# Weights ahead of images, a part of their signs by VectorE, and the second layer's averaging in pieces: a binary two-convolution block

## The chip, the cores and the metric

The kernel runs on the 8 cores of one Trainium2 chip. Each core has TensorE (PE, matrix products into PSUM), VectorE (DVE), ScalarE (ACT), GpSimd (POOL) and SyncE (SP, which here only issues transfers), each with an instruction stream of its own; they wait for one another through semaphores. Transfers that SP and ACT issue run on the core's 16 DMA engines. The metric is the device time in microseconds of the slowest core. The cores don't talk to each other.

## What is computed

A residual block of two binary 3x3 convolutions over 32 images of 256 channels and 28x28 pixels. Weights and inputs are reduced to their signs:

```python
def binarize_weight(w):
    beta = jnp.mean(w, axis=(1, 2, 3), keepdims=True)
    alpha = jnp.sqrt(jnp.sum((w - beta) ** 2, axis=(1, 2, 3), keepdims=True) / fsize)
    wn = (w - beta) / alpha
    ...
    return wb * alpha + beta        # wb is sign(wn)

a1 = binary_activation(x, alpha_a1, beta_a1)          # the sign of (x - beta) / alpha
out = batchnorm(conv3x3(a1, binarize_weight(w1)), g1, b1)
out = out + x
out = maxout(out, pos1, neg1)
x1 = out
a2 = binary_activation(out, alpha_a2, beta_a2)
out = batchnorm(conv3x3(a2, binarize_weight(w2)), g2, b2)
out = out + x1
out = maxout(out, pos2, neg2)
```

The batch norm takes mean and variance over all images, so the first convolution of every image ends before the first normalization begins.

## The kernel before

Each core computes the whole first convolution (256 output channels, in two halves of 128) for all 32 images, and of the second one the 32 output channels that it owns. The channels of its inputs are rotated so that its own come first; nothing is exchanged.

*Loading.* SP issues the first layer's weights first: 2 halves of output channels by `W1_PARTS` = 3 pieces of 768 floats a partition (`wraw`, L372), then images 0 to 2 (`load_x`, L362; there are `X_SLOTS` = 3 buffers), then the second layer's weights (`w2raw`, L376), masks and a table of ones (L377, L378), and then one image after another, each when the image three before it has been signed (`q_ready`). ACT issues the parameters, `c16` (an identity for PE's turns), `identb` and `c32` (constants that are used after the first convolution; L786 to L789). Transfers of one queue are taken in the order of their issue.

*Preparing the weights.* `weight_means` on DVE makes six statistics (`bn_stats`, L888) over 384 values each as the pieces land, aggregates them (L890) and writes the negated mean (L891), once for each half. ACT signs each half against its mean in three groups of taps, `GROUPS` = 3: group i holds the taps of kernel column i (`weight_signs`, L707). The taps of one output channel lie nine floats apart in `wraw`, so a group is read as 768 floats in steps of 36 bytes. DVE packs the two halves' signs into one number, lower + 2046 x upper (L1151), PE turns the packed group (`turn_weights`, L424: three groups of six 128x128 transposes, in order, all ahead of the first product) and ACT copies it to `w1c` (L802). ACT's order is: six weight signs, the sign of image 0 (`signs(0)`, L702), a root (L718), three copies, the sign of image 1. DVE then makes the coefficients of the maxout and averages the second layer's weights, which are loaded by then.

*The loop of the first convolution.* Image n goes through PE in three groups of twelve products (`products`, L558), one group to one double bank of PSUM. ACT takes the upper half out of the packed sum (`upper`, L738), DVE the lower one (`lower`, L972); DVE adds the groups (`add_group`, L980) and makes sums over the image two images back with a correction that PE spreads (`stat_spread`, L510; `statistics`, L987), and ACT squares that (`square`, L743). Group i of image n waits on PE until DVE has taken group i of image n-1. Every fourth image PE also sums channels (`channel_sums`, L496), which waits until group 1 of the image before is taken. In image 0 DVE works out position values (`position_values`, L924 to L936) from the first layer's means. For the second layer, ACT signs `w2raw` by groups (`weight_signs2`, L713) at the ends of the images in `SIGN2_AT` = (1, 2, 3), DVE reduces each group by taps one image later (L1184), takes the position values of layer 2 at the end of image 5, and PE turns the second weights in image 6 (`turn_weights2`).

*Behind it.* Coefficients of the normalization, the second convolution mixed with finishing the first, and the output. The change doesn't touch it, but for the two constants that it needs.

Line numbers, here and in the profile, are those of the kernel before:

Of the kernel before, what the change touches and what calls it, by code (L numbers as in the profile page):

```python
# [18 lines left out]
HALVES = CHANNELS // 128  # L19
# [28 lines left out]

SIGN2_AT = (1, 2, 3)

# [9 lines left out]

W1_PARTS = 3

# [19 lines left out]
def binary_resnet_block(nc, x, w1, w2, params, ident16, rows16, const32, out):  # L82
# [5 lines left out]
    with ctx:  # L88
# [269 lines left out]
        def _(sp):  # L358
# [11 lines left out]
            for o in range(HALVES):  # L370
                for c in range(W1_PARTS):
                    sp.dma_start(wraw[:, o, c * part:(c + 1) * part],  # L372
                                 w1[o * 128:(o + 1) * 128, c * part:(c + 1) * part]).then_inc(w1_loaded[o][c], 16)
            for k in range(X_SLOTS):
                load_x(k)
            sp.dma_start(w2raw, w2).then_inc(w2_loaded, 16)  # L376
            sp.dma_start(masks[:, :, :].rearrange("p a b -> p (a b)"), rows16[:, 128:128 + TILE].bitcast(fp16)).then_inc(masks_loaded, 16)  # L377
            sp.dma_start(place[:, :, 0, :], rows16[:, 128 + TILE:].bitcast(bf16).rearrange(  # L378
                "p (j m) -> p j m", j=QUAD)).then_inc(ones_loaded, 16)
            for k in range(X_SLOTS, IMAGES):  # L380

                sp.wait_ge(q_ready, k - X_SLOTS + 1)
                load_x(k)
# [33 lines left out]
        def _(pe):  # L417
# [20 lines left out]
            def turn_weights2(n):  # L438
                pe.wait_ge(wsign_ready, HALVES * GROUPS + GROUPS)

                pe.wait_ge(lower_ready, GROUPS * (n - 1) + 2)
                for h in range(HALVES):
                    for tap in range(TAPS):
                        at = (h * TAPS + tap) * OWN
                        last = nc.tensor.transpose(prod[:, 1, 1, :].bitcast(fp16)[:, at:at + OWN],
                                                   w2sgn[0:OWN, tap, 128 * h:128 * h + 128], ident[0:OWN, 0:OWN])
                last.then_inc(w2turned, 1)
# [245 lines left out]
        def _(act):  # L693
# [93 lines left out]
            act.dma_start(c16[:, :], ident16).then_inc(c16_loaded, 16)  # L787
            act.dma_start(identb[:, :], rows16[:, 0:128].bitcast(bf16)).then_inc(identb_loaded, 16)
            act.dma_start(c32[:, :], const32).then_inc(c32_loaded, 16)  # L789

            act.wait_ge(cleared, 1)
            nc.scalar.activation(unused, idle, ACT.Sqrt)
            for o in range(HALVES):
                act.wait_ge(wmean_ready, o + 1)
                for i in range(GROUPS):
                    weight_signs(o, i)
            act.wait_ge(sign_ready, 1)
            signs(0)
            take_root(0, root, t[0])
            for i in range(GROUPS):  # L800
                act.wait_ge(wturned, i + 1)
                nc.scalar.activation(w1c[:, GROUP_CHUNKS * i:GROUP_CHUNKS * (i + 1), :].rearrange("p c m -> p (c m)"),  # L802
                                     prod[:, i, 0, :].bitcast(fp16)[:, 0:GROUP_CHUNKS * 128],
                                     ACT.Copy).then_inc(w1_ready, 1)
# [68 lines left out]
        def _(dve):  # L873
# [9 lines left out]

            def weight_means(raw, mv, neg, loaded):
                for c in range(6):
                    if c % (6 // W1_PARTS) == 0:
                        dve.wait_ge(loaded[c // (6 // W1_PARTS)], 16)
                    last = nc.vector.bn_stats(wst[:, c, :], raw[:, c * 384:(c + 1) * 384])  # L888
                link(last)
                link(nc.vector.bn_aggr(mv, wst[:, :, :].rearrange("p a b -> p (a b)")))  # L890
                ts(neg, mv[:, 0:1], -1.0, None, ALU.mult).then_inc(wmean_ready, 1)  # L891

            def sign_coefficients():
# [250 lines left out]
            for o in range(HALVES):  # L1144
                weight_means(wraw[:, o, :], wmv[:, o, :], nbeta[:, o:o + 1], w1_loaded[o])
            copy(t[0], wmv[:, :, 1]).then_inc(var_ready, 1)
            for i in range(GROUPS):

                dve.wait_ge(wsign_ready, GROUPS + i + 1)
                taps = slice(i, TAPS, KERNEL)  # L1150
                stt(wpack[:, taps, :], wsgn[:, 1, taps, :], PACK, wsgn[:, 0, taps, :], ALU.mult,  # L1151
                    ALU.add).then_inc(wpack_ready, 1)
            dve.wait_ge(c16_loaded, 16)

            dve.wait_ge(root_ready, 1)
            maxout_coefficients()
            weight_means(w2raw, wmv2, nbeta2, [w2_loaded] * W1_PARTS)
            for n in range(IMAGES):
# [3 lines left out]
                if n:  # L1162
                    add_group(n - 1, 2, conv_ready)
                lower(n, 1)
                for k in halves_of(n)[1:2]:
                    statistics(k // 2, k % 2)
                add_group(n, 1, two_added)
                lower(n, 2)
                if n == 0:
                    dve.wait_ge(tap_split, 1)  # L1170
# [9 lines left out]
                if n - 1 in SIGN2_AT:  # L1180
                    i = SIGN2_AT.index(n - 1)
                    dve.wait_ge(wsign_ready, HALVES * GROUPS + i + 1)
                    taps = slice(i, TAPS, KERNEL)
# [293 lines left out]
```

## Time and profile before

| | us |
|---|---|
| median of 3 runs (range) | 438.72 (438.64 to 438.87) |
| the profiled execution's own time | 438.6 |
| its span (slowest core, core 3; all cores 433.6 to 436.8) | 436.8 |
| first product on PE | 24.35 |
| PE busy / DVE busy / ACT busy in the span | 366.1 / 394.5 / 349.4 |

The profile is one execution, told for the slowest core. A span runs from the first to the last instruction; the execution's time has 1.8 us around it. In a timeline each row is a start, a duration, the engine, a line, the operation with its tiles (written <- read) and shapes, and in brackets the idle time of the engine just before it with what ended that. The granted clock of PE is told as a share of full speed: 1.00 is 2.4 GHz, 0.50 is 1.2 GHz.

### The profile page before, as it was taken

The page shows a single profiled execution, that of the slowest core. Times are in us where ns is not written, and L with a number is a line of the kernel's source. Part 1 is how long each engine was busy: PE and PEld are TensorE (multiplying, and loading weights), DVE is VectorE, ACT ScalarE, POOL GpSimd, SP SyncE. Part 2 cuts the span into 40 slices and gives each one's busy share as a digit, 9 for nine tenths or more (in the row PEclk, how much of TensorE's full clock was granted, in tenths as well). Part 3 has the DMA queues.
Part 4 walks back from the last instruction along what each step waited for, and adds up shares of the span by engine and source line. Part 5 has one row for each costly group of instructions (what it writes and reads, how often), then busy time and mean ns, then how long its engine had stood idle before and what let it go on. Part 6 is the DMA issues. An engine that isn't in the chain of part 4 may idle for free. (4 is left out here: it accounts for less than half of the span.)

```text
span 436.8 us, 8402 instructions; the slowest of 8 cores (433.6 to 436.8 us)
## 1 busy us (share of the span) xinstructions
PE 366.1 (84%) x3233; PEld 188.2 (43%) x3233; DVE 394.5 (90%) x620; ACT 349.4 (80%) x463; POOL 157.9 (36%) x184
## 2 busy tenths in 40 slices
PE   0189899899999999999999624879989989898963
PEld 0045445455555554545545312234444444444431
DVE  4579989999999999999999987599999999999686
ACT  1898988789899998989977435889889899899055
POOL 7005730440400304006052404437566475565022
PEclk9999989999999999999999965589999999999968
DMA  7978232424334233232070023767867768650006
GB/s 207 341 199 289 83 140 75 147 75 148 94 129 149 95 127 136 91 144 75 2 221 2 1 31 83 248 186 223 251 186 231 216 173 257 210 164 21 2 37 257
DMA packets 19293, 62.75 MB, mean 144 GB/s; under 512 B 3206, under 2 KB 4022, under 8 KB 19126
## 3 DMA queue, kind: packets, MB, share of 16 engines
q1 hardware_dynamic: 18678, 61.92, 44.6%
q8 instruction: 25, 0.41, 0.4%
q10 hardware_dynamic: 576, 0.30, 0.3%
q14 instruction: 14, 0.11, 0.1%
HBM read 55.79 MB, written 3.21 MB: 135 GB/s over the span
## 5 line engine op out<-in xcount | busy, mean ns | idle before, releaser
L558 PE MATMUL prod<-q,w1t 128*128 128x392 f16 (+3 forms) x1152 | 199.2, 330 | 0.7 <-ACT w1t L802 0.7
L558 PEld LDWEIGHTS prod<-q,w1t 128*128 128x128 f16 x1152 | 109.7, 98 | 83.5 <-issue 12.4
L1366 POOL TENSOR_TENSOR late<-late,xs 128x784 f32<-128x784 f32 x32 | 61.3, 1914 | 72.7 <-DVE late L1068 72.7
L780 ACT ACTIVATE q<-late,small 128x784 f16<-128x784 f32 x64 | 66.4, 1037 | 15.5 <-DVE q L1081 7.2
L1068 DVE SCALAR_TENSOR_TENSOR late<-conv,small,prod 128x784 f32<-128x784 int16 x64 | 64.9, 1020 | 8.2 <-PE prod L510 8.1
L743 ACT ACTIVATE late<-late 128x784 f32<-128x784 f32 x64 | 54.7, 855 | 18.2 <-DVE late L987 17.6
L987 DVE SCALAR_TENSOR_TENSOR late<-term,small,conv 128x784 f32<-128x784 f32 x60 | 61.7, 1028 | 6.4 <-PE term L510 6.4
L782 ACT ACTIVATE w1t<-late,small 128x784 f16<-128x784 f32 x64 | 65.9, 1029 | 0.0
L980 DVE TENSOR_TENSOR conv<-conv,late 128x1568 int16<-128x1568 int16 x64 | 65.0, 1015 | 0.1
L972 DVE SCALAR_TENSOR_TENSOR late<-late,prod 128x784 int16<-128x784 int16 x64 | 61.7, 964 | 2.9 <-ACT late L738 2.7
L738 ACT ACTIVATE late<-prod 128x784 int16<-128x784 f32 x64 | 52.5, 820 | 10.8 <-PE prod L558 10.6
L1281 POOL TENSOR_TENSOR vert<-sums 128x420 f16<-128x420 f16 x8 | 7.2, 906 | 144.4 <-ACT sums L762 144.4
L702 ACT ACTIVATE q<-xs,small 128x1568 f16<-128x1568 f32 x32 | 54.0, 1689 | 0.0
L573 PE MATMUL prod<-xs,c 128*128 128x392 f32 x96 | 44.2, 589 | 9.7 <-DVE late L1068 9.0
L602 PE MATMUL prod<-q,w2t 128*32 128x378 f16 (+3 forms) x792 | 37.7, 327 | 1.5 <-DVE conv L1096 1.5
L1081 DVE TENSOR_TENSOR q<-q,w1t 128x1568 f16<-128x1568 f16 x32 | 37.0, 1155 | 0.5 <-ACT w1t L782 0.5
L972 DVE SCALAR_TENSOR_TENSOR conv<-conv,prod 128x784 int16<-128x784 int16 x32 | 30.9, 966 | 0.3 <-ACT conv L738 0.3
L738 ACT ACTIVATE conv<-prod 128x784 int16<-128x784 f32 x32 | 26.1, 815 | 5.8 <-PE prod L558 5.3
L573 PEld LDWEIGHTS prod<-xs,c 128*128 128x128 f32 x96 | 18.7, 217 | 27.5 <-DVE late L1068 16.6
L510 PE MATMUL prod<-box,place 64*128 64x392 f16 x132 | 23.7, 369 | 7.8 <-DVE late L1068 4.0
L602 PEld LDWEIGHTS prod<-q,w2t 128*32 128x32 f16 x792 | 19.1, 96 | 14.7 <-issue 3.3
L510 PEld LDWEIGHTS prod<-box,place 64*128 64x128 bf16 x132 | 6.1, 95 | 35.4 <-issue 19.4
(222 smaller groups left out, 384.0 us busy)
## 6 DMA issues: line engine op xcount, KB each, us to landing
xs<-x SPq DMA_DIRECT2D x32, 784.0 KB, 4.4
xs<-x SPq DMA_DIRECT2D x64, 392.0 KB, 4.8
conv<-late SPq DMA_DIRECT2D x32, 98.0 KB, 4.3
out<-conv SPq DMA_DIRECT2D x8, 392.0 KB, 2.8
conv<-w SPq DMA_DIRECT2D x6, 384.0 KB, 9.0
conv<-w SPq DMA_DIRECT2D x1, 1152.0 KB, 18.6
c<-const ACTq DMA_DIRECT2D x1, 192.0 KB, 10.9
box<-rows SPq DMA_DIRECT2D x2, 85.8 KB
```

Source lines behind the costliest of these rows:

```text
L558: last = nc.tensor.matmul(prod[:, i, r, 0:TILE].rearrange(rc, c=SIDE)[:, part[0], part[1]], w1c[:, GROUP_CHUNKS * i + c, :], window(n, h, ...
L573: nc.tensor.matmul(prod[:, 1, r, 0:TILE], ident32, xs[:, m % X_SLOTS, 1, TILE * r:TILE * r + TILE], start=True, stop=False)
L602: last = nc.tensor.matmul(z2_bank(g, r)[OWN * j:OWN * j + OWN, 0:TILE].rearrange(rc, c=SIDE)[:, part[0], part[1]], w2t[:, h, tap, :], wind ...
L738: nc.scalar.activation(to.rearrange("p (r c) -> p r c", r=2), prod[:, i, :, 0:TILE], ACT.Copy, scale=1.0 / PACK).then_inc(upper_ready, 1)
L743: nc.scalar.activation(z[:, o, :], z[:, o, :], ACT.Square, accum_out=zsq[:, o, n:n + 1]).then_inc(squared, 1)
L780: nc.scalar.activation(inner(m)[:, o, :, :], late[:, slot, o, :].rearrange(rc, c=SIDE), ACT.Sign, bias=bias_sign[:, o:o + 1], scale=scale_ ...
L782: last = nc.scalar.activation(other_sign[:, m % 2, o * PIX:(o + 1) * PIX], late[:, slot, o, :], ACT.Sign, bias=bias_sign[:, o:o + 1], scal ...
L972: stt(to.rearrange("p (r c) -> p r c", r=2), up.rearrange("p (r c) -> p r c", r=2), -PACK, prod[:, i, :, 0:TILE], ALU.mult, ALU.add).then_ ...
L980: tt(whole, whole, hl[:, n % 2, i - 1, :, :].rearrange("p o f -> p (o f)"), ALU.add).then_inc(ready, 1)
L987: stt(z[:, o, :].rearrange("p (r c) -> p r c", r=2), stat_bank(n)[:, :, 0:TILE], boxval[:, o:o + 1], conv[:, n, o, :].rearrange("p (r c) - ...
L1068: stt(late[:, slot, o, :].rearrange("p (r c) -> p r c", r=2), conv[:, m, o, :].rearrange("p (r c) -> p r c", r=2), scale[:, o:o + 1], prod ...
L1366: tt(late[:, slot, 0, :], late[:, slot, 0, :], xs[:, m % X_SLOTS, 0, :], ALU.add).then_inc(x_added, 1)
```

## The change

The first layer's weights come in two pieces a half, not three. SP waits until the first piece of the upper half has landed before it issues images 0 to 2; then it waits until image 0 is signed, issues image 3, and only then the second layer's weights, `identb` and `c32` (which leave ACT's queue), the masks and the ones. Of the upper half's three groups, DVE signs groups 0 and 2 itself, from `wraw`, with a comparison "greater than the mean" and a fused "less than the mean, minus that"; the result is the negated sign, so the packing factor is negated too. ACT signs the three groups of the lower half and group 1 of the upper one, and takes its root ahead of the third copy. The second layer's six statistics leave the stretch ahead of the loop and lie in image 1, two at a time, between DVE's other steps; the second layer's signs, and the reductions behind them, come one image later.

```diff
--- before.py
+++ after.py
@@ -46,7 +46,9 @@
 
 TURN2 = 6
 
-SIGN2_AT = (1, 2, 3)
+MEANS2_AT = 1
+
+SIGN2_AT = (2, 3, 4)
 
 ON_PE = [5, 6, 7]
 
@@ -58,7 +60,11 @@
 
 LAG = 2
 
-W1_PARTS = 3
+W1_PARTS = 2
+
+BY_VECTOR = (0, 2)
+
+SIGNS_BY_SCALAR = GROUPS + GROUPS - len(BY_VECTOR)
 
 
 G1, B1, POS1, NEG1 = 0, 2, 4, 6
@@ -371,13 +377,18 @@
                 for c in range(W1_PARTS):
                     sp.dma_start(wraw[:, o, c * part:(c + 1) * part],
                                  w1[o * 128:(o + 1) * 128, c * part:(c + 1) * part]).then_inc(w1_loaded[o][c], 16)
+            sp.wait_ge(w1_loaded[HALVES - 1][0], 16)
             for k in range(X_SLOTS):
                 load_x(k)
+            sp.wait_ge(q_ready, 1)
+            load_x(X_SLOTS)
             sp.dma_start(w2raw, w2).then_inc(w2_loaded, 16)
+            sp.dma_start(identb[:, :], rows16[:, 0:128].bitcast(bf16)).then_inc(identb_loaded, 16)
+            sp.dma_start(c32[:, :], const32).then_inc(c32_loaded, 16)
             sp.dma_start(masks[:, :, :].rearrange("p a b -> p (a b)"), rows16[:, 128:128 + TILE].bitcast(fp16)).then_inc(masks_loaded, 16)
             sp.dma_start(place[:, :, 0, :], rows16[:, 128 + TILE:].bitcast(bf16).rearrange(
                 "p (j m) -> p j m", j=QUAD)).then_inc(ones_loaded, 16)
-            for k in range(X_SLOTS, IMAGES):
+            for k in range(X_SLOTS + 1, IMAGES):
 
                 sp.wait_ge(q_ready, k - X_SLOTS + 1)
                 load_x(k)
@@ -436,7 +447,7 @@
                 last.then_inc(tap_done, 1)
 
             def turn_weights2(n):
-                pe.wait_ge(wsign_ready, HALVES * GROUPS + GROUPS)
+                pe.wait_ge(wsign_ready, SIGNS_BY_SCALAR + GROUPS)
 
                 pe.wait_ge(lower_ready, GROUPS * (n - 1) + 2)
                 for h in range(HALVES):
@@ -785,19 +796,19 @@
 
             act.dma_start(prm[:, :], params).then_inc(prm_loaded, 16)
             act.dma_start(c16[:, :], ident16).then_inc(c16_loaded, 16)
-            act.dma_start(identb[:, :], rows16[:, 0:128].bitcast(bf16)).then_inc(identb_loaded, 16)
-            act.dma_start(c32[:, :], const32).then_inc(c32_loaded, 16)
 
             act.wait_ge(cleared, 1)
             nc.scalar.activation(unused, idle, ACT.Sqrt)
             for o in range(HALVES):
                 act.wait_ge(wmean_ready, o + 1)
                 for i in range(GROUPS):
-                    weight_signs(o, i)
+                    if o == 0 or i not in BY_VECTOR:
+                        weight_signs(o, i)
             act.wait_ge(sign_ready, 1)
             signs(0)
-            take_root(0, root, t[0])
             for i in range(GROUPS):
+                if i == GROUPS - 1:
+                    take_root(0, root, t[0])
                 act.wait_ge(wturned, i + 1)
                 nc.scalar.activation(w1c[:, GROUP_CHUNKS * i:GROUP_CHUNKS * (i + 1), :].rearrange("p c m -> p (c m)"),
                                      prod[:, i, 0, :].bitcast(fp16)[:, 0:GROUP_CHUNKS * 128],
@@ -881,14 +892,22 @@
                 ins.then_inc(small_step, 1)
                 dve.wait_ge(small_step, steps[0])
 
-            def weight_means(raw, mv, neg, loaded):
-                for c in range(6):
-                    if c % (6 // W1_PARTS) == 0:
-                        dve.wait_ge(loaded[c // (6 // W1_PARTS)], 16)
+            def weight_stats(raw, chunks):
+                for c in chunks:
                     last = nc.vector.bn_stats(wst[:, c, :], raw[:, c * 384:(c + 1) * 384])
+                return last
+
+            def weight_means(last, mv, neg):
                 link(last)
                 link(nc.vector.bn_aggr(mv, wst[:, :, :].rearrange("p a b -> p (a b)")))
                 ts(neg, mv[:, 0:1], -1.0, None, ALU.mult).then_inc(wmean_ready, 1)
+
+            def weight_signs_by_vector(i):
+
+                taps, mean = slice(i, TAPS, KERNEL), wmv[:, 1, 0:1]
+                raw = wraw[:, 1, :].rearrange("p (i k) -> p k i", k=TAPS)[:, taps, :]
+                link(ts(wpack[:, taps, :], raw, mean, None, ALU.is_gt))
+                link(stt(wsgn[:, 1, taps, :], raw, mean, wpack[:, taps, :], ALU.is_lt, ALU.subtract))
 
             def sign_coefficients():
                 a = prm[:, ALPHA:ALPHA + 2]
@@ -1142,30 +1161,42 @@
             dve.wait_ge(prm_loaded, 16)
             sign_coefficients()
             for o in range(HALVES):
-                weight_means(wraw[:, o, :], wmv[:, o, :], nbeta[:, o:o + 1], w1_loaded[o])
+                for c in range(W1_PARTS):
+                    dve.wait_ge(w1_loaded[o][c], 16)
+                    last = weight_stats(wraw[:, o, :], range(6 // W1_PARTS * c, 6 // W1_PARTS * (c + 1)))
+                weight_means(last, wmv[:, o, :], nbeta[:, o:o + 1])
             copy(t[0], wmv[:, :, 1]).then_inc(var_ready, 1)
             for i in range(GROUPS):
-
-                dve.wait_ge(wsign_ready, GROUPS + i + 1)
+                if i in BY_VECTOR:
+                    weight_signs_by_vector(i)
+                    dve.wait_ge(wsign_ready, i + 1)
+                else:
+                    dve.wait_ge(wsign_ready, GROUPS + 1)
                 taps = slice(i, TAPS, KERNEL)
-                stt(wpack[:, taps, :], wsgn[:, 1, taps, :], PACK, wsgn[:, 0, taps, :], ALU.mult,
-                    ALU.add).then_inc(wpack_ready, 1)
+                stt(wpack[:, taps, :], wsgn[:, 1, taps, :], -PACK if i in BY_VECTOR else PACK, wsgn[:, 0, taps, :],
+                    ALU.mult, ALU.add).then_inc(wpack_ready, 1)
             dve.wait_ge(c16_loaded, 16)
 
             dve.wait_ge(root_ready, 1)
             maxout_coefficients()
-            weight_means(w2raw, wmv2, nbeta2, [w2_loaded] * W1_PARTS)
             for n in range(IMAGES):
                 for k in halves_of(n)[0:1]:
                     statistics(k // 2, k % 2)
                 lower(n, 0)
                 if n:
                     add_group(n - 1, 2, conv_ready)
+                if n == MEANS2_AT:
+                    dve.wait_ge(w2_loaded, 16)
+                    weight_stats(w2raw, (0, 1))
                 lower(n, 1)
                 for k in halves_of(n)[1:2]:
                     statistics(k // 2, k % 2)
                 add_group(n, 1, two_added)
+                if n == MEANS2_AT:
+                    weight_stats(w2raw, (2, 3))
                 lower(n, 2)
+                if n == MEANS2_AT:
+                    weight_means(weight_stats(w2raw, (4, 5)), wmv2, nbeta2)
                 if n == 0:
                     dve.wait_ge(tap_split, 1)
                     copy(tapsum[:, 1, :], tap_upper[:, :])
@@ -1179,7 +1210,7 @@
                     copy(t[0][:, 0:1], wmv2[:, 1:2]).then_inc(var_ready, 1)
                 if n - 1 in SIGN2_AT:
                     i = SIGN2_AT.index(n - 1)
-                    dve.wait_ge(wsign_ready, HALVES * GROUPS + i + 1)
+                    dve.wait_ge(wsign_ready, SIGNS_BY_SCALAR + i + 1)
                     taps = slice(i, TAPS, KERNEL)
                     nc.vector.tensor_reduce(tapsum2[:, taps], w2sgn[:, taps, :], axis=AX.X, op=ALU.add)
                 if n == QUAD + 1:
```

## Rows read from the trace of the kernel before

**Rows 1.** The page, part 1: busy us (share of the span) xinstructions, by engine.
```profile
PE 366.1 (84%) x3233; PEld 188.2 (43%) x3233; DVE 394.5 (90%) x620; ACT 349.4 (80%) x463; POOL 157.9 (36%) x184
```

**Rows 2.** Windows: stretch, length; busy PE, PEld, DVE, ACT, POOL; clock, DMA, GB/s.
```profile
42.00:60.00 18.00, 15.95 (x98) 8.13 (x98) 16.28 (x24) 15.91 (x22) 10.29 (x35) 0.91 0.32 114
100.00:150.00 50.00, 49.57 (x321) 27.02 (x319) 48.27 (x70) 45.64 (x71) 9.41 (x12) 1.00 0.36 123
```

**Rows 3.** Timeline of DVE ahead of the loop; the last row is core 5's.
```profile
15.46 1.02 DVE L888 BATCH_NORM_STATS2 wst<-conv 128x6 f32<-128x384 f32 x2 [0.61 <-DMA conv<-w]
...
16.93 0.16 DVE L1146 COPY small<-small 128x2 f32<-128x2 f32 x1
...
21.86 0.96 DVE L1151 SCALAR_TENSOR_TENSOR conv<-conv 128x768 f16<-128x768 bf16 x1 [0.60 <-ACT conv L707]
...
7.62 2.85 DVE L888 BATCH_NORM_STATS2 wst<-conv 128x6 f32<-128x384 f32 x6
```

**Rows 4.** Timeline of ACT: the signs of the upper half.
```profile
17.05 4.78 ACT L707 ACTIVATE conv<-conv,small 128x768 bf16<-128x768 f32 x3 [1.62 <-DVE small L891]
```

**Rows 5.** Timeline of PE: the last turn, the first products.
```profile
22.88 0.82 PE L424 MATMUL prod<-c,conv 128*128 128x128 f16 x6 [0.74 <-DVE conv L1151]
24.35 7.81 PE L558 MATMUL prod<-q,w1t 128*128 128x392 f16 x36 [0.65 <-ACT w1t L802]
```

**Rows 6.** Transfers: weights; image 0; thirteen images; ACT's queue from 5 to 25 us.
```profile
DMA to landing us min/median/max: 3.9/9.0/12.2
...
DMA to landing us min/median/max: 13.6/13.6/13.6
...
DMA to landing us min/median/max: 4.3/6.0/16.6
...
q10 hardware_dynamic: 361, 0.26, 6.1%
```

**Rows 7.** Groups by shape: line, operation, tiles, shapes, count | busy us, mean ns.
```profile
L1087 DVE TENSOR_SCALAR conv<-conv,small 128x784 f32<-128x784 f32 x8 | 4.9, 619 | 0.0
L999 DVE TENSOR_REDUCE small<-conv 128x4 f32<-128x112 int16 x1 | 0.3, 335 | 0.0
L998 DVE TENSOR_REDUCE small<-conv 128x4 f32<-128x112 int16 x1 | 0.3, 272 | 0.0
...
L780 ACT ACTIVATE q<-late,small 128x784 f16<-128x784 f32 x64 | 66.4, 1037 | 15.5 <-DVE q L1081 7.2 <-issue 6.5 <-DVE late L1068 1.7
L707 ACT ACTIVATE conv<-conv,small 128x768 bf16<-128x768 f32 x6 | 9.6, 1656 | 8.2 <-DVE small L891 8.2
```

**Rows 8.** Timeline of DVE: averaging the second weights, and the first step behind it.
```profile
25.38 2.85 DVE L888 BATCH_NORM_STATS2 wst<-conv 128x6 f32<-128x384 f32 x6
...
29.12 0.97 DVE L972 SCALAR_TENSOR_TENSOR conv<-conv,prod 128x784 int16<-128x784 int16 x1 [0.35 <-ACT conv L738]
```

**Rows 9.** Timeline of DVE in images 3 and 4.
```profile
53.53 0.97 DVE L972 SCALAR_TENSOR_TENSOR late<-late,prod 128x784 int16<-128x784 int16 x1 [0.16 <-ACT late L738]
...
57.14 0.95 DVE L1184 TENSOR_REDUCE small<-conv 128x3 f32<-128x768 f16 x1
59.64 1.03 DVE L987 SCALAR_TENSOR_TENSOR late<-term,small,conv 128x784 f32<-128x784 f32 x1 [1.55 <-PE term L510]
```

**Rows 10.** PE's timeline; the window of the clock; core 6's products at the same place.
```profile
54.65 1.21 PE L496 MATMUL prod<-q,c 128*32 128x480 f16 x16 [2.05 <-DVE late L972]
55.79 3.54 PE L558 MATMUL prod<-q,w1t 128*128 128x392 f16 x12
...
85.69 0.99 PE L496 MATMUL prod<-q,c 128*32 128x480 f16 x16 [1.08 <-DVE late L972]
...
112.08 0.99 PE L496 MATMUL prod<-q,c 128*32 128x480 f16 x16
...
56.00:57.00 1.00, 1.00 (x4) 0.43 (x3) 1.00 (x2) 1.00 (x3) 0.00 (x0) 0.50 0.41 169
...
53.19 2.15 PE L558 MATMUL prod<-q,w1t 128*128 128x392 f16 x12
```

## The prediction

> **What bounds the kernel now.** I read the page first: in the slowest core's 436.8 us VectorE (DVE) is busy 90%, TensorE (PE) 84%, ScalarE (ACT) 80% of the time [rows 1]. Shares over stages of different kinds say little, so the stretches come next. From 24.35 us on the first convolution runs, and in its steady part (100 to 150 us) PE is busy 49.57 and VectorE 48.27 of 50 us: two engines tied together, neither with room. In its first part (42 to 60 us) PE falls to 15.95 of 18 us and the granted clock to 0.91 [rows 2]. The change touches the 24 us ahead of that stage and VectorE's work in its first images, so two questions decide: when does the first product start, and who waits in the first images.
>
> *The start.* VectorE's timeline shows its last wait for weights ending at 15.46 us; two statistics, the aggregation and the negation follow, and a small copy starts at 16.93 (ends 17.09); the last packing of signs ends at 22.82 [rows 3]. ScalarE signs the upper half in three pieces, 17.05 to 21.83, then image 0, and copies the turned weights [rows 4]. PE turns the last piece at 22.88 (0.82 us) and starts its products at 24.35 [rows 5]. So the chain is: last weights, mean, three signs, image sign, copy.
>
> *The first images.* The second layer's averaging (six statistics from 25.38, to 28.77 in all) fills a stretch in which VectorE has nothing else to do: its next work, at 29.12, still waits 0.35 us for ScalarE, so it was free at 28.77 [rows 8]. After that VectorE falls behind: it works on position values and packed products, the longest idle that its row then shows is 0.16 us, and only the operation at 59.64 waits for PE again, 1.55 us, so from 58.09 [rows 9]. PE is the one that waits: 2.05 us at the channel sums of image 4, after which the granted clock is 0.50 (1.2 GHz) at 56 to 57 us; it waits 1.08 at the channel sums of image 8, and at those of image 12 no more [rows 10]. So from 34 to about 86 us VectorE sets the pace, and whatever is put into it there PE waits for.
>
> **The change, part by part.**
>
> *Weights ahead of the images.* They are there already: the same queue issues six pieces first, the last of which lands 12.2 us after its issue (VectorE's wait for it ends at 15.46 [rows 3]), and image 0, issued behind them, takes 13.6 [rows 6]. What leaves the way is what ScalarE's queue carried: two constants. That queue's packets from 5 us on took 6.1% of 20 us, 1.22 us of every transfer engine [rows 6]. So the last weights land 1.2 us earlier, at about 14.2. Bounds: nothing gained, if the transfer engines that end last are not those held up; or, at the best, weights so early that VectorE's statistics are the limit: they begin at 7.62 on core 5 [rows 3], twelve of 0.475 (2.85 for six [rows 8]) and two closings of 0.5 make 14.3 us, against 17.0 on core 3 now.
>
> *Halves in two parts, not three.* After the last landing three statistics are left, not two: +0.48. Averages end at 17.01 - 1.2 + 0.48 = 16.3 and the copy at 16.4.
>
> *Signs by VectorE.* Pieces 0 and 2 of the upper half cost a comparison and a fused compare-and-subtract, both over 768 floats that lie 36 bytes apart. No row shows that form on VectorE. Contiguous, a tensor_scalar of 784 floats takes 0.62 us [rows 7] and a two-input operation of 768 halfwords 0.96 [rows 3]. The nearest strided rows are two reductions of 112 elements, 272 ns along rows and 335 ns along columns: 63 ns, or 0.56 ns an element, so 0.43 us for 768 [rows 7]. The two-input one then takes 1.39; the one-input one I put at 0.62 plus half of that, 0.85. ScalarE's own row bounds it above: 1.66 for this view, 1.04 for 784 contiguous floats [rows 7]. So a piece is 0.85 + 1.39 + 0.06 for two waits = 2.30 us, between 1.64 and 3.38. VectorE's order is sign 0, pack 0, pack 1, sign 2, pack 2: 16.4 + 2.30 + 0.96 + 0.89 + 2.30 + 0.96 = 23.8 (now 22.82). PE turns all three pieces before any product: + 0.06 + 0.82 = 24.7, against 24.35. **Start: +0.3 us**, bounds -1.0 (cheap signs) and +2.5 (dear ones), and 16.3 - 14.3 = 2.0 lower with the best load. ScalarE's two signs saved (3.2 us) are worth nothing: image sign and first two copies are done before PE has its third piece, also with the root put ahead of the third copy (0.19 us, behind a wait that lasts longer).
>
> The Trainium skill ("SBUF — State Buffer", Door 1) says that reads want two hits on each 16-byte line, which 36-byte steps never give. This speaks against the change; at the ratio of ScalarE's row (1.6) the two-input signs would take 1.53 and the sum would be 0.3 us more, still inside the dear rival below.
>
> *The images later.* SP's wait for the third of four pieces puts image 0's issue at about 12.5 (a last quarter of the load ahead of 14.2); the median image load of the first thirteen takes 6.0 us [rows 6], so image 0 lands near 18.5 and its sign ends at 20.2, just ahead of the first copy and over three ahead of the last turn. Nothing is lost until it lands after 21.5. Behind SP's second wait (image 0 signed) now stand image 3, the second weights, four constants: landed by about 29 us, used at 40 and later; images from 4 on queue behind them, as they do now. Cost nothing; if the second weights came after 40, VectorE would stand with the next product behind it, microsecond for microsecond.
>
> *The averaging in image 1.* The same 3.39 us (25.38 to 28.77) now lie between VectorE's products of image 1. Its cover is gone: it stands in the stretch where VectorE sets the pace. Up to the channel sums of image 4, 2.5 us show (one of three tap reductions, 0.95 long [rows 9] and about 0.9 from start to start, moves behind them); by those of image 8 all 3.39, less the 0.16 of idle. The tap reductions, one image later each, cost VectorE nothing in sum; ScalarE's three second-layer signs (the strided form, 1.66 each) move with them, and the last now precedes image 5's work, where it may hold VectorE for 0 to 0.65: I take 0.2. **Loop: +3.4 us.** Bounds: 1.7 if VectorE's 1.55 and 0.16 of idle take all they can; 4.8 if the longer stalls bring a second half-clock stretch (on core 6 the twelve products after the same stall take 2.15 us, on core 3 at the lower clock 3.54, 1.4 more) [rows 10]. After image 8 PE sets the pace, so nothing is given back.
>
> *Sum.* Start +0.3, loop +3.4: 3.7 us. The profiled execution took 438.6 us (span 436.8 and 1.8 around it), 0.1 below the median 438.72. So 442.3 and, on the median, 442.4.
>
> **Rivals.**
>
> *Cheap start* (signs at contiguous prices, or the load quick): start -1.0 to -3.0 (both), so 439.1 to 441.1. For it: the dear strided row is ScalarE's, and the reductions are short. Against: the two reductions differ in nothing but the step, and in the load nothing but the two constants stood beside the weights. The Trainium skill ("VectorE: DVE Perf Modes", what auto-detection checks) lets a one-source operation in SBUF with equal outermost dimensions yield two elements a cycle; with it the comparison is 0.62 even here, and the sum 0.5 us less than my price makes it.
>
> *Dear start or second half clock*: start +2.5, or the loop 1.4 more: 443.8 to 446.0.
>
> *The averaging is absorbed* (the other side). Place: images 1 to 8; price: the 3.4 us fall away, if what looks like VectorE's pace is PE's and ScalarE's chain, to which VectorE's statistics of the spread wait anyway (1.55 us at 59.64). Then 439.0 with my start; it is faster than before from the point where the start gains over 0.9 us, which needs signs at the contiguous prices: 437.7. Against it: VectorE's row without a gap for 24 us.
>
> *The change does not do what it says*: the images were behind the weights already, so the load part may be worth nothing: +1.2, 443.6, within the range.
>
> **How the numbers follow.** Forecast 442.4, chance 0.47 (441.2 to 443.8). Cheap start 0.22, dear 0.17, absorbed 0.14, of which 0.11 is faster. A measurement of this kernel can tell about 0.2% (0.9 us) from no change. Faster 0.11; within it 0.10 (0.03 of the absorbed case, 0.07 of the cheap start's lower end); slower 0.79. The range 439.0 to 445.3 leaves out most of the absorbed case below and the far end of the dear one above, about 0.2 together.
>
> **What would show it.** VectorE's last wait for weights ending at 14.2, its two sign forms at 0.85 and 1.39 us, PE's first product at 24.7; PE's wait at the channel sums of image 4 beginning after smaller waits in images 2 and 3, the sums starting 2.8 us later than 54.65; those of image 8 3.7 us later than 85.69; the same spacing from there on. Wrong would make it: sign forms under 0.7 and 1.0, VectorE idle in 40 to 57 us, or an image or the second weights that VectorE or ScalarE waits for.

## The result and the profile after

| | before | after |
|---|---|---|
| median (range), us | 438.68 (437.83 to 438.87) | 443.50 (443.08 to 443.74) |
| ratio, 95% interval | | 1.0109 (1.0095 to 1.0123) |
| profiled execution / its longest span | 438.6 / 436.8 (core 3) | 443.52 / 441.7 (core 0) |
| first product on PE, mean of eight cores (range) | 23.56 (22.71 to 24.35) | 24.29 (23.23 to 25.02) |
| channel sums of image 4 / of image 8, behind the first product, mean | 30.1 / 61.0 | 33.4 / 65.4 |
| last product of the loop, behind the first, mean | 220.8 | 225.2 |
| from there to the end, mean | 190.9 | 190.3 |

The last four rows are read from PE's timelines of the eight cores; a product is timed at its start, and the end is the mean of the eight spans. The change is 4.8 us slower; 442.4 was forecast (439.0 to 445.3). On the slowest cores 0.65 of it lies in the start (25.00 against 24.35 in [rows 5]) and 4.7 in the loop; in the mean of eight cores 0.7 and 4.4.

Timeline of DVE after, core 0, ahead of the loop (compare [rows 3]):

```profile
6.08 2.82 DVE L914 TENSOR_SCALAR small<-prm 128x2 f32<-128x2 f32 x1 [5.12 <-DMA prm<-params]
...
9.41 2.85 DVE L897 BATCH_NORM_STATS2 wst<-conv 128x6 f32<-128x384 f32 x6
...
12.72 2.85 DVE L897 BATCH_NORM_STATS2 wst<-conv 128x6 f32<-128x384 f32 x6
...
16.02 0.16 DVE L1168 COPY small<-small 128x2 f32<-128x2 f32 x1
16.09 1.12 DVE L909 TENSOR_SCALAR conv<-conv,small 128x768 f16<-128x768 f32 x1
17.25 1.58 DVE L910 SCALAR_TENSOR_TENSOR conv<-conv,small 128x768 bf16<-128x768 f32 x1
18.86 1.83 DVE L1176 SCALAR_TENSOR_TENSOR conv<-conv 128x768 f16<-128x768 bf16 x2
20.61 1.12 DVE L909 TENSOR_SCALAR conv<-conv,small 128x768 f16<-128x768 f32 x1
...
23.37 0.96 DVE L1176 SCALAR_TENSOR_TENSOR conv<-conv 128x768 f16<-128x768 bf16 x1
```

No statistic waits for a weight any more. VectorE begins its statistics at 9.41: the parameters landed at 6.08, and an operation on two of them took 2.82 us. From there it works without a gap to the end of the last packing at 24.33. Timelines of ACT and of PE after (compare [rows 4, 5]):

```profile
12.84 6.33 ACT L718 ACTIVATE conv<-conv,small 128x768 bf16<-128x768 f32 x4 [9.68 <-DVE small L903]
19.07 1.68 ACT L713 ACTIVATE q<-xs,small 128x1568 f16<-128x1568 f32 x1
...
25.25 0.81 ACT L813 ACTIVATE w1t<-prod 128x768 f16<-128x768 f16 x1 [2.74 <-PE prod L435]
```

```profile
24.39 0.82 PE L435 MATMUL prod<-c,conv 128*128 128x128 f16 x6 [2.82 <-DVE conv L1176]
25.00 8.06 PE L569 MATMUL prod<-q,w1t 128*128 128x392 f16 x36
...
58.79 0.99 PE L507 MATMUL prod<-q,c 128*32 128x480 f16 x16 [2.29 <-DVE late L991]
59.72 3.80 PE L569 MATMUL prod<-q,w1t 128*128 128x392 f16 x12
...
91.08 0.99 PE L507 MATMUL prod<-q,c 128*32 128x480 f16 x16 [1.08 <-DVE late L991]
...
117.45 0.99 PE L507 MATMUL prod<-q,c 128*32 128x480 f16 x16
```

PE and ACT both wait for VectorE's second signed piece: PE waits 2.82 us for the packing, ACT 2.74 for what PE turns out of it. In the loop the channel sums of image 4 start, behind a wait, at 58.79 (54.65 in [rows 10]), those of image 8 at 91.08 (85.69); from there the delay stays. There is still one stretch at half clock behind the first of them (3.80 for twelve products; 3.54 in [rows 10]). DVE in the first images:

```profile
29.93 0.97 DVE L991 SCALAR_TENSOR_TENSOR conv<-conv,prod 128x784 int16<-128x784 int16 x1 [3.83 <-ACT conv L749]
...
41.32 1.01 DVE L897 BATCH_NORM_STATS2 wst<-conv 128x6 f32<-128x384 f32 x2
...
44.13 1.01 DVE L897 BATCH_NORM_STATS2 wst<-conv 128x6 f32<-128x384 f32 x2
...
45.93 1.01 DVE L897 BATCH_NORM_STATS2 wst<-conv 128x6 f32<-128x384 f32 x2
...
55.38 0.97 DVE L991 SCALAR_TENSOR_TENSOR conv<-conv,prod 128x784 int16<-128x784 int16 x1 [0.53 <-ACT conv L749]
57.67 0.97 DVE L991 SCALAR_TENSOR_TENSOR late<-late,prod 128x784 int16<-128x784 int16 x1 [0.44 <-ACT late L749]
```

It stands idle for 3.83 us where the averaging was [rows 8], and does the averaging in image 1, between steps that show no idle time ahead of them. From 35 to 55 us its timeline shows no wait at all.

### The profile page after: what moved, and what is told of

It reads as the page before. It is cut to its first block and busy times, and to the rows that moved or that the text cites. A ratio compares the mean times of both kernels' runs of the same rounds, so it can differ in the third digit from the quotient of the medians.

```text
span 441.7 us, 8404 instructions; the slowest of 8 cores (438.1 to 441.7 us)
## 1 busy us (share of the span) xinstructions
PE 365.5 (83%) x3233; PEld 188.2 (43%) x3233; DVE 402.4 (91%) x624; ACT 346.1 (78%) x461; POOL 157.6 (36%) x184
## 5 line engine op out<-in xcount | busy, mean ns | idle before, releaser
L754 ACT ACTIVATE late<-late 128x784 f32<-128x784 f32 x64 | 54.6, 853 | 22.8 <-DVE late L1006 22.2
L584 PE MATMUL prod<-xs,c 128*128 128x392 f32 x96 | 42.4, 569 | 9.7 <-DVE late L1087 9.0
L613 PEld LDWEIGHTS prod<-q,w2t 128*32 128x32 f16 x792 | 19.1, 96 | 14.6 <-issue 3.3
L435 PE MATMUL prod<-c,conv 128*128 128x128 f16 x18 | 2.4, 307 | 22.8 <-DVE conv L1176 22.8
```

The costliest lines, as they stand in the source:

```text
L584: nc.tensor.matmul(prod[:, 1, r, 0:TILE], ident32, xs[:, m % X_SLOTS, 1, TILE * r:TILE * r + TILE], start=True, stop=False)
L613: last = nc.tensor.matmul(z2_bank(g, r)[OWN * j:OWN * j + OWN, 0:TILE].rearrange(rc, c=SIDE)[:, part[0], part[1]], w2t[:, h, tap, :], wind ...
L754: nc.scalar.activation(z[:, o, :], z[:, o, :], ACT.Square, accum_out=zsq[:, o, n:n + 1]).then_inc(squared, 1)
```

## The experiments

The first runs test two theories. Theory 1: the loop's part is the averaging without cover, the start's part VectorE's signs. Theory 2: the averaging is absorbed by idle time, and the start or a late load makes the time. Each ratio below is to the kernel before, run beside it.

**The loop alone and the start alone.** The first kernel is the kernel before with the averaging in image 1 and the second layer's signs an image later; the second is the changed kernel with both put back, and the second weights issued behind images 0 to 2.

```diff
 # loop alone, in the kernel before
-SIGN2_AT = (1, 2, 3)
+SIGN2_AT = (2, 3, 4)
-            weight_means(w2raw, wmv2, nbeta2, [w2_loaded] * W1_PARTS)
+                if n == MEANS2_AT: ...     # in three pieces, as in the change
 # start alone, in the changed kernel: the same lines the other way, and
+            sp.dma_start(w2raw, w2).then_inc(w2_loaded, 16)
             sp.wait_ge(q_ready, 1)
             load_x(X_SLOTS)
-            sp.dma_start(w2raw, w2).then_inc(w2_loaded, 16)
```

> The kernel before with one part of the change alone: the second layer's averaging in image 1 and its signs one image later. Theory 1 (the loss is the loop's: 3.4 us of averaging put where VectorE sets the pace, and about 1 us more for ScalarE's signs moved into images with less room): 438.7 + 4.5 = 443.2, with the channel sums of image 8 about 4.7 us later after the first product than the 61.3 of before. Theory 2 (the loop absorbs it, and the loss is the start's, the dear signs on VectorE): 438.7 to 439.7.

> The changed kernel with the averaging ahead of the loop again (second weights issued behind images 0 to 2, signs of the second layer at images 1 to 3): all that is left is the start. Theory 1: the first product on the slowest core about 25.0 (before 24.35), the loop as before: 438.7 + 0.6 = 439.3. Theory 2: 443.

Loop alone: 443.05, ratio 1.0104 (1.0078 to 1.0129), so 4.6 us. Start alone: 439.04, ratio 1.0016 (1.0007 to 1.0026), 0.7 us. Together that is 5.3 against 4.8 measured, equal within these intervals. So the split of theory 1 holds, and theory 2's absorbed averaging is out. What in the start costs the 0.7 is not told apart by these two runs.

**Only the signs of the second layer an image later.**

```diff
-SIGN2_AT = (1, 2, 3)
+SIGN2_AT = (2, 3, 4)
```

> The kernel before with nothing changed but the second layer's signs (and reductions) one image later, at images 2 to 4; the averaging stays ahead of the loop. Theory 1: ScalarE's sign of 1.7 us then precedes image 3's and image 5's work, where it has less room: 438.7 + 0.5, between 0 and 1.2. Rival (the shift costs nothing by itself; what the loop loses beyond 3.4 us comes from the averaging holding up ScalarE): 438.7.

438.88, ratio 1.0020 (1.0007 to 1.0033): 0.9 us (0.3 to 1.4), though VectorE does nothing more. The last product is in the mean 221.8 behind the first (220.8 before, 224.9 in the loop alone), so the shift is 1.0 of the loop's 4.1 there and the averaging 3.1; by the two ratios the averaging is 3.7. The channel sums of image 4 come 30.3 behind the first product, as before (30.1), those of image 8 62.1 (61.0). Timeline of DVE, core 3 of this kernel:

```profile
50.92 0.97 DVE L972 SCALAR_TENSOR_TENSOR conv<-conv,prod 128x784 int16<-128x784 int16 x1 [0.52 <-ACT conv L738]
...
53.21 0.97 DVE L972 SCALAR_TENSOR_TENSOR late<-late,prod 128x784 int16<-128x784 int16 x1 [0.43 <-ACT late L738]
...
73.35 0.95 DVE L1184 TENSOR_REDUCE small<-conv 128x3 f32<-128x768 f16 x1
```

One of the three reductions left the stretch ahead of image 4's sums and freed 0.95 us there, and VectorE waits 0.52 and 0.43 for ScalarE instead, whose strided sign (1.67) comes just ahead; the last reduction now comes at 73.35, ahead of image 8's sums. That it is this exchange is read from these rows and from the sums; the 0.9 is measured.

**Who signs.** All six groups by ScalarE (the packings then wait for its count), or VectorE one and ScalarE two of the upper half:

```diff
-BY_VECTOR = (0, 2)
+BY_VECTOR = ()          # second kernel: (0,)
```

> The changed kernel with all six first-layer groups signed by ScalarE. Theory 1: the averages end as in the changed kernel (16.1 on the slowest core), three ScalarE signs, one image sign and a copy follow in 7.3 us, so products start at 23.4 and not 25.0: 443.5 - 1.6 = 441.9. Rival (VectorE's signs are no slower than ScalarE's, as its part runs beside it): 443.5 or more.

> The changed kernel with VectorE signing one of the three groups of the upper half instead of two, ScalarE the other two; nothing else is touched. Theory (on the slowest core VectorE is what ends the start: two times 2.73 us of signs and three times 0.96 of packing, while ScalarE stands idle for 2.74 ahead of its first copy): the last group is packed 2 us earlier, first product 1.2 to 1.8 us earlier (23.2 to 23.8 for 25.0 on the cores that begin late), 441.7 to 442.4 us. Rival (the averages' end alone sets the start): first product as now, 443.5; or ScalarE's later copies and image signs take it back: 443 or more.

Both theories missed. All by ScalarE: 447.33, ratio 1.0210 (1.0192 to 1.0228); one group: 445.64, ratio 1.0167 (1.0144 to 1.0191). With all signs on ScalarE the start already missed: the first product comes at 24.1 in the mean, 0.2 earlier than in the changed kernel and not 1.6. With one group the start did what was expected: first product at 22.2 in the mean, 2.1 earlier. Both numbers lie in the range of their rivals, whose reason for the one-group kernel was ScalarE's later work. What the two kernels share is a loop that became longer, by a late load. Timeline of ACT, core 3, of the one-group kernel, and of SP there:

```profile
31.49 0.19 ACT L843 ACTIVATE tap_upper<-term 128x9 int16<-128x9 f32 x1
38.49 1.70 ACT L713 ACTIVATE q<-xs,small 128x1568 f16<-128x1568 f32 x1 [6.81 <-DMA xs<-x]
```

```profile
22.62 0.43 SPq L385 DMA_DIRECT2D conv<-w  x1
23.10 0.43 SPq L386 DMA_DIRECT2D identb<-rows  x1
23.57 1.97 SPq L387 DMA_DIRECT2D c<-const  x1
25.58 0.61 SPq L388 DMA_DIRECT2D masks<-rows  x1
26.23 0.52 SPq L389 DMA_DIRECT2D place<-rows  x1
26.80 21.83 SPq L368 DMA_DIRECT2D xs<-x  x6
```

Image 4 is issued at 26.80, behind the second weights and four constants, and lands 11.7 us later, when ScalarE has waited 6.81 us; with all signs on ScalarE the same row shows 4.72. The cores of the one-group kernel show that this wait is the loss: on the four where ScalarE waits 5.36 to 6.81 us for image 4, the last product comes 229.2 to 230.1 behind the first; on the four where it waits 1.52 to 2.87, 225.5 to 225.9, close to the changed kernel's 225.2. ScalarE has the same signs on all eight. In the changed kernel that image lands just in time: its sign starts at 34.43 without a wait on core 0; on two cores it waits 1.40 and 1.00 us, and on three others image 5's waits 0.32 to 0.75.

**Image 4 ahead of that block**, in the one-group kernel and in the changed kernel:

```diff
-            sp.wait_ge(q_ready, 1)
-            load_x(X_SLOTS)
+            for k in (X_SLOTS, X_SLOTS + 1):
+                sp.wait_ge(q_ready, k - X_SLOTS + 1)
+                load_x(k)
             sp.dma_start(w2raw, w2).then_inc(w2_loaded, 16)
```

> The kernel with one group signed by VectorE, in which the start was 2 us earlier and the time 2 us later, with one move more: image 4 is issued ahead of the second layer's weights and the four constants (on the sign of image 1), not behind them. Theory (that image's load, 6.81 us late for its sign, ate the start's gain): no wait ahead of image 4's sign, first product near 23.0 on the slowest cores, last product 225 us behind it as in the changed kernel, 441.3 to 442.2 us. Rival (ScalarE, with one sign more in the start, is what lost the time): 444.5 to 446.

> The changed kernel with that same move alone. Theory (in the changed kernel image 4 lands 0.3 us ahead of its sign, so its place in the queue costs nothing yet): 443.0 to 443.7 us, channel sums of image 8 still 65 to 66 us behind the first product. Rival (part of the loop's 4.7 us is that late load, on the cores where it lands after 34.4): 441.5 to 442.5, channel sums of image 8 at 63 to 64.

Both theories missed: 445.54, ratio 1.0172 (1.0156 to 1.0187), and 447.77, ratio 1.0220 (1.0205 to 1.0235). The first number lies in its rival's range, but not for the rival's reason: image 4 is in time now, and image 5, next behind the block, is late. ACT of the second kernel, core 3:

```profile
34.40 1.71 ACT L714 ACTIVATE q<-xs,small 128x1568 f16<-128x1568 f32 x1
...
43.90 1.70 ACT L714 ACTIVATE q<-xs,small 128x1568 f16<-128x1568 f32 x1 [6.54 <-DMA xs<-x]
```

On the four cores of this kernel where image 5 waits 6.07 to 7.34 us, the last product comes 228.5 to 230.1 behind the first; on the four with 2.57 to 3.86, 225.6 to 226.6. So the block of 1.6 MB costs whichever image comes next behind it, if that image is wanted too soon: it landed 12.9 us behind the block's first issue in the changed kernel (21.15 to 34.1, core 0), 15.9 in the one-group kernel (22.62 to 38.5, core 3). In the changed kernel ScalarE's wait for VectorE (2.74) puts off the first signs of the loop and so gives the image time; that a faster start alone closes this gap is what the one-group kernel shows.

**Why VectorE starts late.** Three kernels: the operations on the parameters between the halves' statistics; GpSimd's zeroing only behind them; and SP's wait ahead of the images taken out.

```diff
 # 1
-            sign_coefficients()
             for o in range(HALVES):
+                if o == 1:
+                    dve.wait_ge(prm_loaded, 16)
+                    sign_coefficients()
 # 2
+            pool.wait_ge(sign_ready, 1)
             for s in range(Q_SLOTS):
 # 3
-            sp.wait_ge(w1_loaded[HALVES - 1][0], 16)
```

> The changed kernel with the five small operations on the parameters (lines 914 to 918) moved from ahead of the first statistics of the weights to between the two halves'. Theory (the start is late because VectorE stands at these operations until 7.6 to 9.4 us, while the first weights land near 6 and the last near 12): first statistics at 6 us, the copy that ends the averages at 14.3 (16.02 now), first product 1.3 to 2.0 earlier on the cores that began at 9.2 to 9.4, the loop as long as in the changed kernel, 441.5 to 442.3 us. Rival (the weights' landing, or ScalarE's strided signs, set the start anyway): first product as now, near 24.9 on the slowest, 443.5.

> The changed kernel, but GpSimd begins zeroing the four padded planes and the strip only once the sign's coefficients are there; VectorE's order is untouched. If the zeroing is what stretches VectorE's first operation on the parameters (2.82 us on core 0): that operation takes 0.2 us wherever the parameters land, the statistics start 0.7 us behind the parameters, 5.9 to 9.4 by core, and the time is 0 to 1 us lower than the changed kernel's (the cores where the parameters land at 8.7 stay late), 442.5 to 443.5. Rival (the duration that the trace shows is only a late landing of the parameters): the statistics start at 7.6 to 9.4 as now.

> The changed kernel without the wait of SP's queue ahead of the images (three images of 1.2 MB in the queues together with the weights). If that wait is what brings the weights early (last at 12.1 us): the last weights land 1 to 2 us later, at 13 to 14, VectorE waits for them, first product up to 1.5 later, 443.5 to 445. Rival (the two constants that left ScalarE's queue did it, as the prediction has it, or it costs nothing since the statistics start late): the weights land by 12.3, 443.2 to 443.7, with images landing 1 to 2 us earlier.

Nothing of this moves the time: 443.17, ratio 1.0106 (1.0089 to 1.0122); 443.36, 1.0109 (1.0091 to 1.0126); 443.45, 1.0114 (1.0095 to 1.0132). But the traces tell who did what. GpSimd's zeroing in the changed kernel (core 0):

```profile
0.73 7.93 POOL L1400 MEMSET q<- 128x902 f32 x10 [0.29 <-POOLq L1501]
```

With the zeroing put off (core 3), GpSimd and DVE:

```profile
8.89 7.92 POOL L1401 MEMSET q<- 128x902 f32 x10 [8.45 <-DVE small L918]
```

```profile
8.00 0.17 DVE L914 TENSOR_SCALAR small<-prm 128x2 f32<-128x2 f32 x1 [7.04 <-DMA prm<-params]
...
8.74 1.47 DVE L897 BATCH_NORM_STATS2 wst<-conv 128x6 f32<-128x384 f32 x3
...
16.03 1.02 DVE L1168 COPY small<-small 128x2 f32<-128x2 f32 x1
```

The operation takes 0.17 us on all eight cores, wherever the parameters land, and the small copy that had taken 0.16 now takes 1.02, beside the zeroing that has moved there. The strided comparison behind it takes 1.74 there (1.12 without the zeroing). So it was the zeroing that stretched the operation, and putting it off moves the loss to the copy and the comparison: the first product comes at 24.40 in the mean, not earlier than 24.29. The Trainium skill ("SBUF — State Buffer", Who interferes with whom) names copies and tensor_scalar as operations that can need a port pair shared with GpSimd and then wait for its whole instruction; these rows agree in which operations are stretched. The 2.82 us in the changed kernel are longer than one piece of the zeroing (0.79).

With the operations moved, the statistics start at 4.7 to 7.4, but wait 0.21 to 3.02 us for the second quarter of the weights, and the first product is only 0.2 earlier in the mean (24.09), not 1.3 to 2.0: there the load itself is next. Without SP's wait (an image is 784 KB, not the 1.2 MB of the expectation) the last weights land 1.0 later in the mean of eight cores (13.5 against 12.5; 14.6 before), and VectorE waits for them again on five cores: 14.19 on core 3, [0.22 <-DMA conv<-w]. Issue to landing of the four pieces, first in the changed kernel (core 0), then without the wait (core 7):

```profile
DMA to landing us min/median/max: 4.1/8.1/10.0
```

```profile
DMA to landing us min/median/max: 6.6/10.0/12.3
```

**A version out of what helped.** One group signed by VectorE, its operations on the parameters between the halves, the averaging and the second signs where they were before, the second weights between images 1 and 2 and the constants behind image 4, so that the block is split and its large part lies where no image is wanted (the edits shown before are left out):

```diff
-            for k in range(X_SLOTS):
-                load_x(k)
-            sp.wait_ge(q_ready, 1)
-            load_x(X_SLOTS)
-            sp.dma_start(w2raw, w2).then_inc(w2_loaded, 16)
+            load_x(0)
+            load_x(1)
+            sp.dma_start(w2raw, w2).then_inc(w2_loaded, 16)
+            load_x(2)
+            for k in (X_SLOTS, X_SLOTS + 1):
+                sp.wait_ge(q_ready, k - X_SLOTS + 1)
+                load_x(k)
```

> A version out of the parts that helped: the weights ahead of the images, the parameters' operations between the halves' statistics, VectorE signs one group only (ScalarE the other two), the second layer's weights loaded between images 1 and 2 and averaged in one run ahead of the loop as before, its signs in images 1 to 3 as before, and the four small constants behind image 4. Theory: averages end at 14.3, the last group is packed at 19.7 to 20.7 instead of 22.82 in the kernel before, first product 20.5 to 22 (24.35 before), the second averaging is done by 25 and hidden in VectorE's 3.83 us of idleness ahead of its first work in the loop, the loop as long as before: 435.5 to 437.5 us. Rival (image 4 or the second weights land late as in the run with all signs on ScalarE, and the gain is lost again): 438 to 440.

437.52, ratio 0.9983 (0.9975 to 0.9992): 0.7 us faster than before, small but clear of the interval. The last product is in the mean 221.3 behind the first (220.8 before), with ScalarE signing two groups of the upper half here too; so its extra sign is not what lengthened the loop of the one-group kernel. On core 3, its slowest, PE's first product comes at 22.89 (24.35 on the slowest core before); VectorE's averaging ends at 28.9 and is itself the last to be ready:

```profile
23.64 0.16 DVE L924 TENSOR_TENSOR small<-prm 128x2 f32<-128x2 f32 x1 [1.60 <-ACT small L731]
...
25.53 2.86 DVE L899 BATCH_NORM_STATS2 wst<-conv 128x6 f32<-128x384 f32 x6
...
28.85 0.96 DVE L993 SCALAR_TENSOR_TENSOR conv<-conv,prod 128x784 int16<-128x784 int16 x1
```

Hence the next, with half of it in that idle time, and two loads moved as its expectation says:

```diff
+            dve.wait_ge(w2_loaded, 16)
+            weight_stats(w2raw, range(3))
             dve.wait_ge(root_ready, 1)
             maxout_coefficients()
-            dve.wait_ge(w2_loaded, 16)
-            weight_means(weight_stats(w2raw, range(6)), wmv2, nbeta2)
+            weight_means(weight_stats(w2raw, range(3, 6)), wmv2, nbeta2)
```

> The version above with three moves: the second layer's weights directly behind image 0 (they landed at up to 25.5 us there), half of their averaging ahead of VectorE's wait for the root, where it stood idle for 1.6 us, and the four small constants behind image 5, whose sign had waited 1.67 us for its load. Theory: VectorE's first work in the loop 0.7 us earlier (28.85 there on the slowest core), image 5's sign without a wait, 436.5 to 437.2 us. Rival (the loop's pace is set by VectorE's total, and both idle times are made up for later): 437.5 as before it; or image 1's later landing costs 0.3: 437.8.

437.09, ratio 0.9979 (0.9967 to 0.9991), 1.3% under the changed kernel (0.9979 / 1.0109). Its interval overlaps that of the version above, so the last step by itself is not shown to help. The first product is at 21.5 in the mean, 2.1 earlier than before, and the last 220.5 behind it (220.8 before). The mean span falls by 2.3 us (435.3 to 433.0), the time by 0.9: it goes by the slowest core, and on that one (core 5) the last product is 222.7 behind the first.

## Why the prediction was nearly right

*Weights' load, predicted to end at 14.2 and to set the averages: failed.* It ends at 12.5 in the mean, 2.1 earlier than before, and at 13.4 on the latest core (15.4 before). With SP's wait out it is 1.1 earlier than before, where the prediction put 1.2 for the two constants; but that kernel also loads in four pieces for six and issues the second weights later, and no run takes the constants alone. SP's wait, to which the prediction gave nothing, brings another 1.0. And it is not the load that sets the averages: on core 0 VectorE starts at 9.41 for another reason. So the copy that closes the averages starts at 16.02 and ends at 16.18 (16.4 put), close by accident.

*Signs by VectorE: mis-sized.* They take 1.12 and 1.58 us for 0.85 and 1.39. The fused form takes 0.62 more than the contiguous 0.96 it was worked out from, just what ScalarE's step costs (1.66 against 1.04, [rows 7]), and 0.55 more than the two-input row over floats (1.03, [rows 9]); the 0.96 has 16-bit inputs, so the 0.62 mixes the step with the type. The one-input form takes 0.50 more than the contiguous 0.62; the half share put there was a guess. A piece is 2.77 with its start of packing behind it, not 2.30, so two pieces cost 0.9 more. The Trainium skill's rule on 16-byte lines ("SBUF — State Buffer", Door 1), taken at ScalarE's ratio, had given 1.53 for the second form; 1.58 agrees better than the price taken. By its two elements a cycle for the comparison ("VectorE: DVE Perf Modes", What auto-detection actually checks) the prediction had 0.62; the strided form took 1.12, so that price did not come.

*Start: +0.3 put, +0.65 on the slowest core, +0.7 by the start alone.* The two errors above go against each other: the signs begin 0.3 earlier than put and take 0.9 longer. That ScalarE's saved signs are worth nothing held: it waits 2.74 us. What the prediction didn't ask is whether two groups are too many: one gives 2.1 us.

*Images later, cost nothing: no cost is seen, but the slack is nearly gone, and the reason failed.* "Behind SP's second wait ... images from 4 on queue behind them, as they do now" took the present slack for granted. In the kernel before it was not so: the second weights are issued at 6.48, seventeen microseconds ahead of image 3 (SP's timeline):

```profile
6.48 0.65 SPq L376 DMA_DIRECT2D conv<-w  x1
...
23.44 38.69 SPq L362 DMA_DIRECT2D xs<-x  x9
```

In the changed kernel the block lands by 31.8 on core 0 (21.15 to 23.28 at issue, 8.5 to 8.9 each), not by 29, and image 4 at 34.1 for its sign at 34.43. The slack is 0.3 us there and gone on five cores. The two that wait longest for image 4 (1.40 and 1.00 us) still have their last product 225.0 and 224.7 behind the first, no later than the mean. But the four runs above, in which that queue shifts against the signs, are 2.5 to 4.9 us slower than the changed kernel by their ratios. The landing of image 4 against its sign should have been worked out like the others.

*Averaging in image 1, 3.4 less 0.16: held.* 3.1 by the traces, 3.7 by the times of the two runs; no idle time of VectorE took it up, and the absorbed case is out.

*The second signs an image later, 0.2: mis-sized.* 0.9 to 1.0. It was looked for at image 5 alone; the reduction's own freed time, counted as 0.9 gained up to image 4 (+2.5 there), was lost to ScalarE in the same place: image 4's sums are 3.3 later in the mean, image 8's 4.4 (3.4 put).

*Change does not do what it says* (443.6, near the measured time): out as a cause, since the weights do come earlier and the averages end at 16.18 for 17.09 on the slowest cores. *No second half-clock stretch* came. Of the profiled executions, 4.9 us apart where 3.7 was summed, 0.35 is missing in the start and 1.3 in the loop; 0.4 came back behind it (190.9 us on core 0, 191.3 on core 3 before).

## What to carry to other kernels

Work moved into a loop costs about its length where its engine sets the pace, but a small step moved between two engines can cost too: ask which wait fills the slot that it leaves. A block of transfers ahead of a stream of images is paid by the image that comes next behind it, so work out each landing against its use, and again after every gain ahead of it. Where a load is made earlier, look for what else the first consumer waits for before counting the gain.

## What was not expected of the hardware

VectorE's tensor_scalar on two floats a partition takes 0.17 us by itself and, in the changed kernel, up to 2.82 beside GpSimd's zeroing (ten pieces of 0.79 us, 0.73 to 8.66), while its statistics run at 1.47 for three beside the same zeroing. A first layer's load of 2.3 MB ends 1.0 us earlier when the images' issue waits for its third quarter, at no cost in time here.
